# Rotary products of a batch's second head group: moved to the border between batches

**Trace summary.** One profiled execution on the slowest core, in us unless ns is written; L12 is line 12 of the kernel. 1 busy time (PEld: TensorE's weight loads), 2 busy tenths in 40 slices (PEclk: granted clock), 3 DMA queues, 4 the chain that ended last, 5 costly groups with the idle time before them and its releaser, 6 DMA issues.

```text
span 2136.3 us, 31379 instructions
## 1 busy us (share of the span) xinstructions
PE 2037.1 (95%) x10860; PEld 1702.6 (80%) x10860; DVE 1402.4 (66%) x4061; ACT 850.8 (40%) x2155; POOL 824.3 (39%) x905
## 2 busy tenths in 40 slices
PE   5979999999999999999999999999999999999987
PEld 2447888888878888788888888788888888788876
DVE  4546666666666667676676666766666766766654
ACT  2324433344433444244333444334442544344431
POOL 2114434354244442444343542444424543444422
PEclk9989999999999999999999999999999999999997
DMA  8976553655656553575536555555535655365541
GB/s 325 386 250 166 150 143 129 188 141 152 179 164 160 130 169 104 180 178 149 144 131 192 133 153 178 163 161 144 162 105 183 175 156 166 120 196 133 151 143 60
DMA packets 115749, 352.20 MB, mean 165 GB/s; under 512 B 14066, under 2 KB 14226, under 8 KB 113544
## 3 DMA queue, kind: packets, MB, share of 16 engines
q1 hardware_dynamic: 112440, 339.08, 54.8%
q0 software_dynamic: 3152, 11.10, 1.3%
HBM read 220.03 MB, written 29.43 MB: 117 GB/s over the span
## 4 chain that ended last, share of the span: by engine, by line
PE 77%; DVE 10%; ACT 5%; DMA 3%; POOL 3%; issue 1%; SPq 0%; POOLq 0%; DVEq 0%; ACTq 0%
PE mb L311 15%; PE mb L313 15%; PE mb L312 15%; PE mb L417 5%; PE sk L311 5%; PE sk L313 5%; PE sk L312 5%; PE sk L406 3%; PE sk L405 3%; DVE pT L1249 2%; ACT pr L931 2%; PE mb L483 1%; DMA acc<-in_wmod 1%; DVE sk L1232 1%; DVE acc L1296 1%
## 5 line engine op out<-in xcount | busy, mean ns | idle before, releaser
L1719 POOL TENSOR_TENSOR pr<-pr,rsm 128x128 f32<-128x128 f32 (+3 forms) x512 | 368.4, 720 | 926.7 <-DVE rsm L1243 921.2
L931 ACT ACTIVATE pr<-sk,nb 128x128 f32<-128x128 f32 (+3 forms) x512 | 269.9, 527 | 446.4 <-DVE nb L1235 445.9
L1249 DVE TENSOR_TENSOR pT<-mb,pT 128x128 fp32r<-128x128 f32 (+3 forms) x512 | 236.8, 484 | 50.7 <-ACT pT L938 48.1
L1232 DVE CUSTOM_DVE_ANT_0 sk<-sk,cst 128x128 f32<-128x128 f32 (+3 forms) x512 | 249.0, 486 | 25.2 <-PE sk L406 25.2
L938 ACT ACTIVATE pT<-mb 128x128 fp32r<-128x128 f32 (+3 forms) x512 | 204.6, 437 | 106.1 <-PE mb L417 96.5
L417 PE MATMUL mb<-cst,pr 128*128 128x128 f32 x1280 | 208.2, 279 | 15.4 <-DVE qa L1178 9.0
L311 PE MATMUL sk<-kvT,qa 128*128 128x128 f32 (+3 forms) x512 | 192.9, 377 | 28.9 <-DVE pT L1249 13.5
L1178 DVE SCALAR_TENSOR_TENSOR qa<-mb,qbias,qa 128x512 fp32r<-128x512 f32 x128 | 95.2, 748 | 152.6 <-ACT qa L893 152.6
L417 PEld LDWEIGHTS mb<-cst,pr 128*128 128x128 f32 x1280 | 151.5, 142 | 37.9 <-DVE qa L1178 15.1
L1714 POOL TENSOR_TENSOR rr<-rr 128x512 fp32r<-128x512 f32 x124 | 161.1, 1320 | 28.9 <-ACT rr L926 28.9
L313 PE MATMUL sk<-kvT,qa 128*128 128x128 f32 (+3 forms) x512 | 167.5, 327 | 0.0
(11 more groups left out here) (214 smaller groups left out, 4912.2 us busy)
## 6 DMA issues: line engine op xcount, KB each, us to landing
kk<-rr SPq DMA_DIRECT2D x256, 256.0 KB, 4.7
wvo<-wvo_d SPq DMA_DIRECT2D x32, 2048.0 KB, 8.1
wp<-wp_d SPq DMA_DIRECT2D x129, 384.0 KB, 4.6
q<-rr SPq DMA_DIRECT2D x256, 128.0 KB, 3.7
wr<-wr_d SPq DMA_DIRECT2D x33, 768.0 KB, 5.8
xn<-in_x SPq DMA_DIRECT2D x16, 1024.0 KB, 10.6
pT<-base_d SPq DMA_DIRECT2D x8, 2048.0 KB, 8.0
rr<-in_heads_w SPq DMA_DIRECT2D x16, 576.5 KB, 7.8
```

The lines of the kernel that those rows point to most:

```text
L931: nc.scalar.activation(pr[:, j % 2, o:o + w], sk[i][:, 0:w], ACT.Exp, bias=nb[:, j % 2, i:i + 1], scale=-1.0, accum_out=sm[:, j % 2, i:i + ...
L1232: nc.vector.tensor_tensor_reduce(ps, ps, maskt[:, S - w:S], -SCALE, 3.0e38, ALU.add, ALU.min, nmx[:, j % 2, i:i + 1]).then_inc(s_min, 1)
L1249: nc.vector.tensor_tensor(pTv[:, LO, at[0], at[1]], mb[pl.slot("m")][:, 0:w].rearrange("p (k n) -> p k n", n=P), pTv[:, HI, at[0], at[1]], ...
L1719: nc.gpsimd.tensor_tensor(pr[:, j % 2, o:o + w], pr[:, j % 2, o:o + w], rsm[:, j % 2, i:i + 1].broadcast_to([P, w]), ALU.mult).then_inc(p_ ...
```

**Old kernel.**

| quantity | before |
|---|---|
| median of 3 runs | 2127.28 us (2120.99 to 2128.0) |
| profiled execution, its own time | 2138.11 us |
| its span | 2136.3 us |
| mean granted TensorE clock | 0.979 |
| TensorE matmul busy | 2037.1 us (95%) |
| VectorE busy | 1402.4 us (66%) |
| ScalarE busy | 850.8 us (40%) |
| GpSimd busy | 824.3 us (39%) |

**Task.**

```python
kv_c = x @ W_kvd + b_kvd                      # latent of keys and values, 128 wide
keys_r = _apply_rope(heads(kv_c @ W_kr + b_kr, RD))      # RD = 64
q_c = x @ W_qd + b_qd                         # latent of queries, 384 wide
queries_r = _apply_rope(heads(q_c @ W_qr + b_qr, RD))
q = jnp.concatenate([queries_c, queries_r], axis=-1)
k = jnp.concatenate([keys_c, keys_r], axis=-1)
scores = jnp.einsum('bhqd,bhkd->bhqk', q, k) * scale
...                                           # causal mask
probs = jax.nn.softmax(scores, axis=-1)
ctx = jnp.einsum('bhqk,bhkd->bhqd', probs, values)
...
x = x + ga * (ctx @ W_o + b_o)
h = _layernorm(x, axis=-1) * (1 + cb) + sb
result = jnp.einsum('bsd,od->bso', h, base_w) + base_b   # the base products
...                                           # top 2 of 8 experts, low-rank, gated, added
x = x + gb * result
```

**Modification.** All four rotary products of a batch's second group stand between the second and the third base product at the border (for the first batch: ahead of its first scores), in the lists of TensorE and VectorE. Their two sums on GpSimd follow the gating of the experts' middle product. ScalarE's high parts and GpSimd's low parts stay in the first group, the high parts of the queries a little earlier. The load of the second group's query weights goes into the set-up, for the first batch.

```diff
@@ tensor, before the first scores
             shiftT()
+            spin(1, KK, 0)
+            spin(1, KK, 1)
+            spin(1, QQ, 0)
+            spin(1, QQ, 1)
@@ tensor, group(), first
                     for i in range(NT):
                         score(1, i, after_y=True)
-                    spin(n + 1, KK, 0)
-                    spin(n + 1, KK, 1)
-                    spin(n + 1, QQ, 0)
...
                 score(2, 1)
-                if not last:
+                if not first and not last:
                     spin(n + 1, QQ, 1)
@@ tensor, border
-                for t in range(NT - 1):
-                    base(t)
+                base(0)
+                base(1)
+                if more:
+                    spin(n0 + NG + 1, KK, 0)
+                    spin(n0 + NG + 1, KK, 1)
+                    spin(n0 + NG + 1, QQ, 0)
+                    spin(n0 + NG + 1, QQ, 1)
+                base(2)
@@ sync
+                if h == 13:
+                    after_spin(0)
...
-            after_spin(0)
@@ scalar, group()
                 score(2, 2)
+                if first:
+                    spun(n + 1, QQ)
                 score(2, 3)
...
-                if not last:
+                if not first and not last:
                     spun(n + 1, QQ)
@@ gpsimd, border, after the gating
+                if more:
+                    spin_sum(n0 + NG + 1, KK)
+                    spin_sum(n0 + NG + 1, QQ)
```

More of the change, by code:

```diff
@@ L565, in group @@
                 score(2, 1)
-                if not last:
+                if not first and not last:
                     spin(n + 1, QQ, 1)
-                elif more:
+                elif last and more:
                     feature(1)
-                else:
+                elif last:
                     project(0)
@@ L745, in wr_load, with after_spin @@
                 sp.dma_start(wr[:, :, :, :].bitcast(F32), wr_d[n % NG]).then_inc(wr_in, 16)
+            def after_spin(n):
+                sp.wait_ge(m_full, told["spin", QQ, n, 1])
+                wr_load(n + 1)
             for h in range(NH):
@@ L785, in after_query @@
                 wp_load(n + 2)
-            def after_spin(n):
-                sp.wait_ge(m_full, told["spin", QQ, n, 1])
-                wr_load(n + 1)
             def after_project(n):
@@ L1000, in _ @@
             pl.done("shiftT")
+            pl.done("spin", "spin", "spin", "spin")
             for i in range(NT):
@@ L1014, in group @@
                         score(1, i)
-                    pl.done("spin", "spin", "spin")
                 elif not last:
@@ L1049, in group @@
                     spun(n + 1, KK)
+                if not first and not last:
                     pl.done("spin")
-                elif not more:
+                elif last and not more:
                     pl.done("project")
@@ L1773, in _, with group @@
             spin_sum(0, QQ)
+            spin_sum(1, KK)
             for i in range(NT):
                 normalise(0, i)
-            def group(n, last, more):
+            spin_sum(1, QQ)
+            def group(n, first, last, more):
                 normalise(1, 0)
@@ L1813, in batch @@
                 for g in range(NG):
-                    group(n0 + g, g == NG - 1, more)
+                    group(n0 + g, g == 0, g == NG - 1, more)
                 if more:
```

**Forecast.** The prediction took TensorE, busy in 95% of the span, to bound the kernel. A gain of 4 us from the start and some 3 us from the borders, weighing both clock cases, gave 2120 us, range 2094 to 2134.

**Effect.** New time over old: 1.020, so slower.

The changed kernel took 2169.04 us (median of 4 runs, 2163.05 to 2175.24) against 2127.64 us for the kernel before (4 runs, 2120.99 to 2132.48). The ratio is 1.020, with a 95% interval of 1.015 to 1.024: slower by 2%, and outside the range that was given.

The account below looks back on a forecast made before the run.

Parts of the forecast that it names:

- TensorE sets the time, and no arithmetic is removed: Whole kernel: TensorE is busy in 95% of the span; the change can only fill idle time or spare the half clock.
- With the products at the border the second group's pack comes some 6 us earlier relative to TensorE's work, and the wait for it goes: up to 5.7 us a batch: End of each batch's first group: the 1.62 us wait for packed rotary tiles goes, gaining up to 5.7 us a batch.
- The first group lacks filler, ScalarE's copy of the rotary keys waits for the last head's pack, and the second head's context product is 2.8 us late: First group: losing 5.6 us of TensorE filler, with ScalarE's copy due near 418.6 but packs landing near 420, idles TensorE 2.8 us.
- The two cancel: the old loss is 5.7 us with its clock, the new one 6.2 us: Seven batches: 6.2 us new against 5.7 old, near zero net; if the clock holds, about 3 us gained per batch.
- At the start the products fill a wait of 5.62 us, and of some 8 us the packs, late behind the large loads, take back half: 4 us: Program start: products fill the 5.62 us pack wait and keep the clock up; about 8 us, half taken back by late packs.
- The strongest way to slower is a wait of 1.5 us a batch ahead of the next head's scores, 2136 us: Eight batches: ScalarE's delayed queue makes TensorE wait before the next head's scores, 1.5 us each; slower by over 0.3% had 0.15.
- The border takes the products without a wait: Border between batches: VectorE was idle long enough there for the 5.6 us of products.

**Why the prediction was wrong.**

The main cause is the DMA queue. The change puts the moved products ahead of a batch's first group. Counted from the border, the group's bulk loads (`acc`, the gates, the next input `xn` and the weights `wr` and `wp`) begin 5.0 to 5.7 us later, and the packs of the second group's rotary parts only 0.7 to 1.1 us later. So the packs are issued closer behind 3.7 MB of bulk loads, of which at least the last 1.2 MB are still under way. The last DMA that the second group's first scores need took 7.4 to 10.5 us to land instead of 4.6 to 4.8, and TensorE, which has 5.6 us less to do in that stretch, waited 2.5 to 5.1 us for it in each batch instead of 1.6 to 1.7. With 1.5 MB of those loads issued behind the packs and nothing else altered, the changed kernel fell from a ratio of 1.020 to 1.0004, and this wait was gone in all seven batches; the same move in the kernel without the change gave 0.998.

- *TensorE sets the time, and no arithmetic is removed.* Right: 10860 matmuls in both, and the span's growth is idle time (22.4 us) and matmuls at a lower mean clock (14.4 us).
- *With the products at the border the second group's pack comes some 6 us earlier relative to TensorE's work, and the wait for it goes: up to 5.7 us a batch.* This step failed. In the second batch the pack was issued with 4.6 us of TensorE's work left ahead of those scores, where it had been 2.4, so it came 2.2 us earlier and not 6. That would still have been enough at the old landing time: with part of the loads moved behind it, it landed in 4.7 us and the wait was gone. But it landed in 7.4 to 10.5 us, and the wait grew. The forecast gave this pack no landing time of its own. The median over the whole program, 4.7 us, could not warn: it is still 4.7 us after the change, as 256 such DMAs hide the few that matter. The loads could be seen in the trace before: `acc` took 11.7 us from issue to landing there, and `xn` 13.6 us.
- *The first group lacks filler, ScalarE's copy of the rotary keys waits for the last head's pack, and the second head's context product is 2.8 us late.* Right in kind, and nearly in size: the copy waited 1.01 us for the `kk` DMA and began at 419.97 us ("near 420"), and TensorE waited 2.48 us, 2.1 to 2.3 in the later batches. With this copy moved behind all four transposes of the second head the wait fell to 0.31 us. The 3.4 us from the end of the scores to the pack's issue were counted from the start of a matmul of 0.39 us; from its end they are 3.0, and nothing hung on it.
- *The two cancel: the old loss is 5.7 us with its clock, the new one 6.2 us.* Wrong because of the failed step: both waits now stand in each of the seven later batches, 15 to 18 us apart. In the third batch the clock fell behind each of the two.
- *At the start the products fill a wait of 5.62 us, and of some 8 us the packs, late behind the large loads, take back half: 4 us.* Right in kind and near in size: 5.1 us at the first border. In 136 to 160 us TensorE is busy 21.7 us at a clock of 0.93, where it had been 16.1 us at 0.72. What comes back is a wait of 5.34 us for the third head's pack, which landed 16.0 us after its issue. So the forecast had packs that land late behind bulk loads in its sum for the start, and left them out in the seven later batches.
- *The strongest way to slower is a wait of 1.5 us a batch ahead of the next head's scores, 2136 us.* Those waits were 0.9 us at most, 3.8 us in all, and not what mattered. By its own terms this case adds up to 2135 us (12 us less the start's 4).
- *The border takes the products without a wait.* Right: from 381 to 404 us, with the products in it, TensorE is busy 23.00 of 23.00 us. VectorE stood idle for 1.90 us ahead of its part and did it from 392.43 to 398.68 us.

The stretches of the changed kernel's third batch show the clock. Columns are PE, PEld, DVE, ACT and POOL busy time, granted clock, DMA share and GB/s: a wait that ends at 674.60, then 0.61; a wait that ends at 692.19, then 0.50.

```profile
674.00:678.00 4.00, 3.40 (x13) 3.17 (x14) 2.46 (x7) 2.96 (x7) 4.00 (x5) 0.61 0.92 211
678.00:682.00 4.00, 4.00 (x30) 3.82 (x30) 2.50 (x10) 2.17 (x8) 2.86 (x3) 0.97 0.99 385
...
692.00:696.00 4.00, 3.81 (x16) 3.75 (x17) 1.39 (x6) 0.91 (x3) 0.00 (x0) 0.50 0.26 81
696.00:700.00 4.00, 4.00 (x14) 3.27 (x14) 0.86 (x3) 1.29 (x4) 0.40 (x1) 0.66 0.00 0
```

What stays open is how the bulk loads hold the packs back, by order or by shared bandwidth: no run here issued the packs from another queue. The Trainium skill, "DMA: Bandwidth & Descriptors", section "Queues, rings and completion order", says that an issuing engine's transfers go through one row of rings, one on each DMA engine, and that each ring is consumed in order, though a later write may finish before an earlier one. The changed kernel's second batch fits both halves. The last needed `kk` landed at 438.9 us, behind `wp`, the last load ahead of it, at 436.4; but the pack's first `q`, issued at 429.65, had landed at 434.7, ahead of `wp`, which was issued at 421.31.

**What to carry to other kernels.**

To have an operand ready earlier is worth only what its transfer lands earlier: look at what is under way on the queue at the new time of issue, in the rows of that stretch, and not at the median time to landing of the whole program. Work that is moved also moves what stands behind it: here the bulk loads of the group went with it, and the pack did not. When work that filled a latency is moved away, the waits behind it come due together, so place small transfers that the next stage waits for ahead of bulk loads that have time. Here the move of the products lost 2% by itself. With part of the bulk loads issued behind the packs and ScalarE's copy behind the transposes, the kernel took 2112.31 us, 0.9% less than the kernel before the change.

**What the runs showed of the hardware.**

The granted clock does not answer a given wait in the same way each time. In the kernel before, the same 1.6 to 1.7 us wait (with one of 0.7 us shortly ahead) stood at the same place in seven batches. TensorE then ran at 1.2 GHz for some microseconds in the second to sixth batch, for less time in the sixth, and stayed at 2.4 GHz in the seventh and eighth. Stretches of 10 us from the third and the seventh batch of the kernel before; columns are PE busy time, granted clock, DMA share and GB/s.

```profile
688.00:698.00 10.00, 8.51 (x32) 0.66 0.58 137
...
1683.00:1693.00 10.00, 8.80 (x55) 1.00 0.75 185
```

In the profiled run of the kernel before with the loads late, those waits, here 1.5 to 1.8 us, were still there, the mean clock was 0.986 instead of 0.979, and TensorE was busy 2023.6 us instead of 2037.1 with the same matmuls. So in these two kernels a wait of that size cost either its own length or, as an estimate from 10 us at 0.66, about 3.4 us more, and one profile of a kernel is not enough to say which.
